# Own-row buffers, weight-piece order and the last row tile of an eight-core attention and ternary-FFN layer

### Which function is being tuned?

```python
# x: (2, 4096, 2048); causal attention with 16 heads and 4 key-value heads
x = layernorm(x + attention(x, w_dq, w_uq, w_dkv, w_ukv) @ w_o)
xq = int8_round_per_row(x)                       # 127 / max|x| of the row
h  = relu(xq @ ternary(w_up))**2                 # w_up 4096 x 2048
y  = int8_round_per_row(h) @ ternary(w_down)     # w_down 2048 x 4096
out = layernorm(x + y)
# ternary(w): round(w / mean|w|) clipped to -1..1, times mean|w|
```

### What does the change do?

Tile 6's x rows get a buffer of their own (`y1_6`, in space that `hmx` and `idenf` use later), so their load is no longer behind a store; tile 7's x rows are loaded once tile 4 is stored. The first write of `hmx` takes the place of its memset and waits for tile 6's store. Four up pieces stand two places sooner in the stream, `wint(0)` to `wint(5)` stand one tile sooner or in place of the up stage, and the weight sums on ScalarE end with tile 4. Tile 6 is turned before the last block of tile 7. In the last column block tile 6 is finished before tile 7 is begun, and tile 7 is normed in quarters by VectorE and ScalarE and stored in four parts.

```diff
@@ -102,8 +102,8 @@
 
 for k in range(48, 64):
     STREAM.append(("ws", k))
-    if k in (53, 56, 59, 62):
-        STREAM.append(("wf", (k - 53) // 3))
+    if k in (51, 54, 57, 60):
+        STREAM.append(("wf", (k - 51) // 3))
 STREAM += [("wf", k) for k in range(4, NPC)]
 SLOT, LAND, PRIOR = {}, {}, {}
 _uses, _user = [0] * 6, [None] * 6
@@ -230,7 +230,7 @@
         y2 = [at(f"y2_{t}", D, F32, R_Y + 8192 * t) for t in range(4)]
         y2 += [at(f"y2_{t + 4}", D, F32, R_Q + 8192 * t) for t in range(4)]
         yt = [at(f"yt{i}", D, F32, R_K + 16384 + 8192 * i) for i in range(2)]
-        y1 = y2[0:4] + [yt[t % 2] for t in range(4)]
+        y1 = y2[0:4] + [yt[0], yt[1], at("y1_6", D, F32, R_I + 8192), yt[0]]
         xqA = at("xqA", OWN * D, BF16, R_Q)
         xqT = [xqA[:, t * D:(t + 1) * D] for t in range(OWN)]
 
@@ -261,6 +261,7 @@
         dn1536 = small("dn1536", 1)
         sc = small("sc", 48)
         mv = small("mv", OWN * 2)
+        off7 = small("off7", 1)
         mv1 = small("mv1", OWN * 2)
         bst = small("bst", OWN * 24)
         bst1 = bst
@@ -319,8 +320,9 @@
         def order(oc):
 
             if oc == 3:
-                for p_ in range(4):
+                for p_ in range(3):
                     yield from ((2 * p_, 0), (2 * p_ + 1, 0), (2 * p_, 1), (2 * p_ + 1, 1))
+                yield from ((6, 0), (6, 1), (7, 0), (7, 1))
             else:
                 for half in range(2):
                     for q in range(OWN):
@@ -388,12 +390,18 @@
                     piece(item)
                 residual(4)
                 residual(5)
+                residual(6)
                 for item in STREAM[N5 + 6:]:
                     piece(item)
-                for t in range(OWN):
+                for t in range(OWN - 1):
                     s.wait_ge(dve4_, c("dve", "out", t))
                     s.dma_start(out=out_own[t * P:(t + 1) * P, :], in_=y2[t][:]).then_inc(out_stored, 16)
-                s.wait_ge(out_stored, 16 * OWN)
+
+                for k in range(2):
+                    s.wait_ge(dve4_, c("dve", "out7", k))
+                    s.dma_start(out=out_own[7 * P:8 * P, k * 512:(k + 1) * 512], in_=y2[7][:, k * 512:(k + 1) * 512]
+                                ).then_inc(out_stored, 16)
+                s.wait_ge(out_stored, 16 * (OWN + 3))
 
             @blk.gpsimd
             def _(p):
@@ -457,20 +465,19 @@
                         p.wait_ge(pe4_, c("pe", "w", n - 8))
                     elif n == 4:
                         p.wait_ge(dve3, c("dve3", "xq", 7))
-                        p.wait_ge(spilled[2], 16)
+                        p.wait_ge(spilled[1], 16)
                         p.wait_ge(spilled[3], 16)
                     p.wait_ge(dve4_, c("dve", "wint", n))
                     p.tensor_scalar(wq[n % 8][:], ringi[SLOT[("wf", n)]][:], 1.0, -1.0,
                                     op0=ALU.min, op1=ALU.max).then_inc(pool4_, 1)
                     c.up("pool", "wq", n)
 
-                for t in range(2, 6):
-                    clip(t - 2)
-                    if t >= 4:
-
-                        p.wait_ge(spilled[t - 4], 16)
-                        p.dma_start(out=y1[t + 2][:], in_=x_own[(t + 2) * P:(t + 3) * P, :]
-                                    ).then_inc(xres_landed[t + 2], 16)
+                for n in range(4):
+                    clip(n)
+
+                p.wait_ge(spilled[0], 16)
+                p.wait_ge(dve3, c("dve3", "xq", 4))
+                p.dma_start(out=y1[7][:], in_=x_own[7 * P:8 * P, :]).then_inc(xres_landed[7], 16)
 
                 for n in range(4, NPC):
                     clip(n)
@@ -767,6 +774,8 @@
                             c.up("pe3", "su")
                         if k == 0 and t >= 2:
                             xturn(t - 2)
+                        elif k == 2 and t == 7:
+                            xturn(6)
 
 
                 def up(ic, b, half):
@@ -888,9 +897,7 @@
                     for half in range(2):
                         for b in range(4):
                             up(ic, b, half)
-                            if ic == 0 and half == 0 and b == 0:
-                                xturn(6)
-                            elif ic == 0 and half == 0 and b == 2:
+                            if ic == 0 and half == 0 and b == 2:
                                 xturn(7)
                             elif ic == 0 and half == 1 and b == 1:
                                 e.wait_ge(dve3, c("dve3", "wtd"))
@@ -1156,14 +1163,13 @@
                 done3(v.memset(dn1536[:], -1536.0))
                 v.wait_ge(act2, c("act2", "exp", len(PAIRS) - 1))
                 done3(v.tensor_copy(iden16[:], iden), "iden16")
-                v.wait_ge(pe2, c("pe2", "wunit", 63))
-                done3(v.tensor_copy(idenf[:], iden))
-                done3(v.memset(hmx[:], 0.0))
                 own3()
                 done3(v.tensor_reduce(wt[:, 0:1], wsum[:, 0:32], axis=AX.X, op=ALU.add), "wtu")
                 for t in range(OWN):
                     for k in range(4):
                         cols = y1[t][:, k * 512:(k + 1) * 512]
+                        if t == 7 and k == 3:
+                            xcopy(6)
                         v.wait_ge(pe3, c("pe3", "out", t, k))
                         v.wait_ge(xres_landed[t], 16)
                         done3(v.tensor_tensor(cols, bank(k), cols, op=ALU.add), "y", t, k)
@@ -1190,8 +1196,8 @@
                     done3(v.tensor_scalar(xq[t][:], y1[t][:], sc[:, 16 + t:17 + t], 1536.0, op0=ALU.mult, op1=ALU.add),
                           "xq", t)
                     done3(v.tensor_scalar(sq1[:, t:t + 1], sc[:, t:t + 1], supv[:], 1.0 / 127.0, op0=ALU.mult, op1=ALU.mult))
-                    for n in {2: (0,), 3: (1,), 4: (2,), 5: (3,)}.get(t, ()):
-                        wint(n)
+                    if 1 <= t <= 6:
+                        wint(t - 1)
                 own3()
                 done3(v.tensor_tensor(sq1[:], sq1[:], sq1[:], op=ALU.mult))
                 own3()
@@ -1210,7 +1216,10 @@
                     so_far = hmx[:, half * 512:(half + 1) * 512]
                     if ic or b:
                         v.wait_ge(dve4_, c("dve", "hmx", ic, b - 1, half) if b else c("dve", "hmx", ic - 1, 3, half))
-                    done(v.tensor_tensor(so_far, bnk, so_far, op=ALU.max), "hmx", ic, b, half)
+                        done(v.tensor_tensor(so_far, bnk, so_far, op=ALU.max), "hmx", ic, b, half)
+                    else:
+                        v.wait_ge(spilled[2], 16)
+                        done(v.tensor_scalar(so_far, bnk, 0.0, None, op0=ALU.max), "hmx", ic, b, half)
                     if (ic, b) == (7, 3):
                         c.at[("dve", "hmx", half)] = c.now("dve")
                     k = (ic * 4 + b) * 1024 + half * 512
@@ -1257,7 +1266,7 @@
                     done(v.bn_stats(bst[:, q * 24 + oc * 6:q * 24 + oc * 6 + 6], cols))
 
 
-                wint_at = {(0, 0): (4, 5), (0, 1): (6,), (0, 2): (7,), (7, 0): (32, 33), (7, 1): (34,), (7, 2): (35,), (7, 3): (36,)}
+                wint_at = {(0, 1): (6,), (0, 3): (7,), (7, 0): (32, 33), (7, 1): (34,), (7, 2): (35,), (7, 3): (36,)}
                 for ic in range(1, 7):
                     for k in range(4):
                         wint_at[ic, 2 * k] = (4 * (ic + 1) + k,)
@@ -1268,9 +1277,9 @@
                         if (ic, j) == (7, 4):
                             factors(0)
                         square(ic, j % 4, j // 4)
-                        if ic == 0 and j == 0:
-                            xcopy(6)
-                        elif ic == 0 and j == 2:
+                        if (ic, j) == (1, 0):
+                            done(v.tensor_copy(idenf[:], iden))
+                        if ic == 0 and j == 2:
                             xcopy(7)
                         elif ic == 0 and j == 5:
                             v.wait_ge(pe4_, c("pe", "sd"))
@@ -1316,8 +1325,12 @@
                                                  op0=ALU.add), "mv", q)
                             v.wait_ge(act4_, c("act", "rstd", q))
                             own()
-                            done(v.tensor_scalar(y2[q][:], y2[q][:], mv[:, q * 2:q * 2 + 1], mv[:, q * 2 + 1:q * 2 + 2],
-                                                 op0=ALU.subtract, op1=ALU.mult), "out", q)
+                            if q == 7:
+                                done(v.tensor_scalar(off7[:], mv[:, 14:15], mv[:, 15:16], -1.0, op0=ALU.mult, op1=ALU.mult), "off7")
+                            for k in range(2 if q == 7 else 1):
+                                cols = y2[q][:, k * 512:(k + 1) * 512] if q == 7 else y2[q][:]
+                                done(v.tensor_scalar(cols, cols, mv[:, q * 2:q * 2 + 1], mv[:, q * 2 + 1:q * 2 + 2],
+                                                     op0=ALU.subtract, op1=ALU.mult), *(("out7", k) if q == 7 else ("out", q)))
 
             @blk.scalar
             def _(a):
```

(12 more changed lines are left out.)

### What does the profiler show before the change?

One profiled execution on the slowest core, in us unless ns is written; L12 is line 12 of the kernel. 1 busy time (PEld: TensorE's weight loads), 2 busy tenths in 40 slices (PEclk: granted clock), 3 DMA queues, 4 the chain that ended last, 5 costly groups with the idle time before them and its releaser, 6 DMA issues.

```text
span 1081.4 us, 16669 instructions; the slowest of 8 cores (1070.9 to 1081.4 us)
## 1 busy us (share of the span) xinstructions
PE 965.9 (89%) x5177; PEld 467.3 (43%) x5248; DVE 690.5 (64%) x992; ACT 472.1 (44%) x539; POOL 287.0 (27%) x173
## 2 busy tenths in 40 slices
PE   1688768898999999999999969999999999999996
PEld 1566643333433333334444434444444444444442
DVE  0389867687767666635887765555557998442444
ACT  1056656788998999993323211111111552000000
POOL 2677543122222222200011032222224213422200
PEclk9899979999999999999999989999999999999999
DMA  9999901889799989749579743444446815844033
GB/s 279 338 337 329 338 35 53 257 262 317 257 308 300 302 274 323 270 156 291 177 214 308 251 161 117 156 151 145 148 147 222 270 58 167 262 154 152 34 156 156
DMA packets 33201, 233.34 MB, mean 216 GB/s; under 512 B 3680, under 2 KB 4832, under 8 KB 5088
## 3 DMA queue, kind: packets, MB, share of 16 engines
q1 hardware_dynamic: 30384, 220.22, 61.7%
q10 hardware_dynamic: 2448, 9.96, 2.7%
q0 software_dynamic: 288, 2.10, 0.6%
HBM read 219.69 MB, written 12.58 MB: 215 GB/s over the span
## 4 chain that ended last, share of the span: by engine, by line
PE 70%; DMA 11%; DVE 8%; issue 5%; ACT 3%; POOL 2%; SPq 0%; DVEq 0%; ACTq 0%; POOLq 0%
PE ps L789 19%; PE ps L876 15%; PE ps L619 11%; PE ps L643 9%; DMA ring<-x_pc 7%; PE ps L742 5%; PE ps L846 4%; PE ps L659 3%; ACT e L1411 2%; DMA yt<-x_own 1%; DVE ring L1141 1%; DMA x_dram<-yt 1%; POOL xT L409 1%; DMA ring<-w_pc 1%; PE ps L499 1%
## 5 line engine op out<-in xcount | busy, mean ns | idle before, releaser
L1411 ACT ACTIVATE e<-ps,negB 128x1024 bf16<-128x1024 f32 (+2 forms) x288 | 289.0, 1040 | 39.5 <-PE ps L619 27.8
L463 POOL TENSOR_SCALAR wq<-ring 128x2048 bf16<-128x2048 int32 x64 | 129.0, 2025 | 431.4 <-DVE ring L1141 243.3
L789 PE MATMUL ps<-xqA,wq 128*128 128x512 bf16 x1024 | 223.2, 380 | 1.7 <-POOL wq L463 1.7
L619 PE MATMUL ps<-q,kf 128*128 128x512 bf16 (+3 forms) x561 | 163.1, 364 | 17.7 <-ACT e L1411 11.9
L876 PE MATMUL ps<-wq,hT 128*128 128x512 bf16 x753 | 165.1, 379 | 0.8
L643 PE MATMUL ps<-e,zt 128*128 128x512 bf16 (+3 forms) x564 | 160.8, 365 | 4.1 <-ACT e L1411 3.1
L789 PEld LDWEIGHTS ps<-xqA,wq 128*128 128x128 bf16 x1024 | 100.3, 98 | 122.5 <-issue 3.5
L452 POOL CAST wob<-ring 128x2048 bf16<-128x2048 f32 x32 | 61.0, 1908 | 226.3 <-DMA ring<-wo_pc 112.5
L1472 ACT ACTIVATE rl<-ps 128x512 f32<-128x512 f32 x64 | 38.2, 597 | 183.1 <-PE ps L789 164.2
L876 PEld LDWEIGHTS ps<-wq,hT 128*128 128x128 bf16 x768 | 75.1, 98 | 90.6
L742 PE MATMUL ps<-wp,q 128*128 128x512 bf16 x501 | 112.6, 383 | 1.1 <-DVE yt L1169 0.6
(11 more groups left out here) (158 smaller groups left out, 1034.0 us busy)
## 6 DMA issues: line engine op xcount, KB each, us to landing
ring<-w_pc SPq DMA_DIRECT2D x128, 1024.0 KB, 7.2
ring<-x_pc SPq DMA_DIRECT2D x32, 1024.0 KB, 13.8
ring<-wo_pc SPq DMA_DIRECT2D x32, 1024.0 KB, 9.8
out_own<-y SPq DMA_DIRECT2D x8, 1024.0 KB, 3.9
y<-x_own SPq DMA_DIRECT2D x4, 1024.0 KB, 8.3
x_dram<-yt ACTq DMA_DIRECT2D x4, 1024.0 KB, 10.9
y<-x_dram ACTq DMA_DIRECT2D x4, 1024.0 KB, 10.1
yt<-x_own SPq DMA_DIRECT2D x2, 1024.0 KB, 24.3
```

The lines of the kernel that those rows point to most:

```text
L463: p.tensor_scalar(wq[n % 8][:], ringi[SLOT[("wf", n)]][:], 1.0, -1.0, op0=ALU.min, op1=ALU.max).then_inc(pool4_, 1)
L619: i = e.matmul(ps[:, at0 + o_:at0 + o_ + w], Kf[:, ko:ko + P], rhs, start=True, stop=not p_.diag)
L789: i = e.matmul(bank(bnk), wq[n % 8][:, k % 4 * 512 + b * P:k % 4 * 512 + (b + 1) * P], ap3(xqA, half * 4 * D + k * P, [[OWN * D, P], [D, 4 ...
L1411: a.activation(E[k % 3][:, 0:p_.width], ps[:, at0:at0 + p_.width], AF.Exp, scale=CSC, bias=negB[:, p_.n:p_.n + 1]).then_inc(act2, 1)
```

### How long did it take before?

| what | value |
|---|---|
| time, median of 3 | 1085.01 us |
| the profiled execution: its own time, and its span | 1083.23 us, 1081.4 us |
| spans of the 8 cores | 1070.9 to 1081.4 us (core 4 the slowest) |
| TensorE busy, core 4 | 965.9 us, 89% of the span |
| TensorE, 541 to 581 us: busy of 40.0 us | 39.79 us |
| TensorE, 581 to 645 us: busy of 64.0 us, core 4 (other cores) | 51.88 us (53.28 to 57.66 us) |
| TensorE, 645 to 833 us: busy of 188.0 us | 187.80 us |
| DMA share, 581 to 596 and 596 to 614 us | 0.98 and 0.94 |
| TensorE's turnings of two successive tiles, start | 551.56 and 566.26 us |
| one 1 MB store of `out_own`, issue to landing, median | 3.9 us |

### Did it help?

The kernel now needs 0.51% less time.

| | before | after |
|---|---|---|
| median | 1084.51 us (1083.64 to 1085.35, 4 runs) | 1078.75 us (1076.13 to 1080.0, 4 runs) |
| ratio | | 0.9949, 95% interval 0.9934 to 0.9964 |
| profiled execution: time, span | 1083.23 us, 1081.4 us | 1078.66 us, 1077.0 us |
| spans of the cores | 1070.9 to 1081.4 us | 1071.0 to 1077.0 us |

What follows compares the result with a forecast made beforehand. The prediction took TensorE to bound the kernel around the change, standing for tiles 6 and 7 whose x rows come late. It summed 9 us on the slowest core and 2 us at the end to 11 us: 1074 us, range 1069.5 to 1080.5.

Steps and rivals of the forecast that it cites:

- What bounds: Around the change TensorE bounds, standing between 581 and 637 us because VectorE's first adds of tiles 6 and 7 await x rows.
- VectorE starts tile 7 about 7.5 us sooner: With tile 6's x rows there, VectorE starts tile 7 about 602.5 us, 7.5 us sooner than 610.00.
- The risk it named: Tile 4's store and tile 7's load come some 12 us later than counted, giving 1088 us; a smaller part likely.
- TensorE waits 2 us for tile 5's copies: Before turning tile 6 TensorE waits some 2 us; the up product's second half starts near 626.5 us, saving 10.5 us on core 4.
- the prediction's path: On core 4 TensorE ends the output layer near 610.5 us, three up groups at 621 us, starts the second half near 626.5 us.
- Other cores gain 2 to 3 us less than core 4: Cores 1, 2 and 5 stood 2 to 3 us less in this stretch, so the slowest core gains about 9 us.
- Tile 7's chain starts 0.8 us sooner at the end: At the kernel's end tile 7's chain starts 0.8 us sooner, since tile 6 is out of VectorE's way.
- The quarters land 1.2 us sooner: At the end, tile 7's 1.35 us norm and 4.4 us store become quarters, the last landing perhaps 1.2 us sooner.

### Why was the prediction right in kind and too large?

The main cause of the measured 5.8 us is that tile 6's x rows have a buffer of their own. Before, VectorE could not start tiles 6 and 7 until a store had freed the shared buffer and the x rows had landed in it; tile 7 started 29.0 us behind the turning of tile 4, and after the change 21.6 us. With the buffer and the edits that make room for it alone the kernel took 1079.7 us against 1084.6 us of its own runs of before (ratio 0.9941, interval 0.9904 to 0.9978); with all the rest of the change and only the buffer taken back it took 1093.9 us, slower than before (ratio 1.0082, interval 1.0043 to 1.012), in part since the moved weight sums then hold up the x rows. The prediction has 11 us and the measured gain is about half of it: the kind of gain is right, and one term is almost twice too large.

The steps of the prediction:

- What bounds: TensorE, standing for tiles 6 and 7, whose x rows come late. Right.
- VectorE starts tile 7 about 7.5 us sooner: right in size, as far as the start of the stretch is taken off. The prediction has 602.5 us with the turning of tile 4 at 580.97 us, a distance of 21.5 us; measured 21.6 us. The risk it named, that tile 4's store comes behind all weight sums and tile 7's rows land too late, was real up to the last step: on core 4 the store went out 3.8 us ahead of the turning of tile 4, where it was 13.6 us ahead before, and the rows were still there when VectorE came to them.
- TensorE waits 2 us for tile 5's copies, runs to the second half and starts it 10.5 us sooner on core 4: this is the term that was mis-sized. The stretch behind the turning of tile 4 is 5.5 us shorter there. The second half starts 48.9 us behind that turning, not 45.5 us, and its first matmuls are slow as well. Three things were missing. The wait ahead of tile 6's turning (2.65 us) drops TensorE's granted clock to 0.50, which costs 1.5 us on core 4 and delays the rounding of tile 7 by as much; on core 5 it does not, and everything behind it comes 1.5 us sooner. An operation of 8 columns on VectorE takes 1.77 us instead of 0.17 us beside a clip on GpSimd, and lengthens the wait for tile 7's copy from 1.18 to 2.84 us, by 1.66 us. And that wait drops the clock again: 8.75 us for 32 matmuls that take 7.07 us. Together 1.5 + 1.7 + 1.7 = 4.9 us of the 5.0 us that are missing. On the one core of the changed kernel with tile 7 stored whole on which none of the three happened, the second half starts 45.7 us behind the turning: there the prediction's path came out.
- The lost part was to be had. It was neither TensorE's nor VectorE's work but VectorE's order: with the copy of tile 5 placed ahead of a weight piece, and that of tile 7 ahead of two squares, the waits fall from 5.5 to under 1 us, no matmul of the stretch runs at half clock, and the time is 1069.8 us, 9.3 us below that of the changed kernel with tile 7 stored whole, which ran beside it (7.9 us by the stretch). The prediction left both copies in their place and priced the first by the wait alone.
- Other cores gain 2 to 3 us less than core 4, so 9 us of 10.5 us: not borne out as it stands. The three it names, 1, 2 and 5, gained 4.8, 1.3 and 5.3 us in the stretch, core 4 5.5 us: 0.2 to 4.2 us less. Core 5 owes its 5.3 us in part to the clock that did not fall; core 7 gained 0.1 us, since it had waited least before. Which core is slowest is set by when it leaves attention (575.9 to 582.7 us over the cores of both kernels). There the two profiled executions differ by up to 4.2 us on one core, in either direction, and their medians by 0.2 us. The slowest core after came to the stretch 1.7 us later than the slowest before; nothing in the runs ties that to the change.
- Tile 7's chain starts 0.8 us sooner at the end, since tile 6 is out of its way: right, 0.7 us on core 4. The quarters land 1.2 us sooner: wrong, they give nothing. The prediction took the time of a store to shrink with its bytes; the last quarter is ready 1.83 us after the scale, where a whole tile takes 1.35 us, and lands in 3.3 us or more where 1 MB takes 3.9 us. From the scale to the end of the span it is 5.8 us with quarters and 5.6 us with a whole tile, both on core 4. With tile 7 stored whole and the new order kept, the tail is 8.62 to 8.72 us against 8.70 to 9.80 us.
- The rest of the change, the weight pieces and sums sooner and tile 6 turned ahead of tile 7's last block, was not priced by itself. It gave nothing as it stands. With the buffer alone the median stretch is 55.5 us; with all of the change it is 57.6 us, and 56.9 us in the kernel with tile 7 stored whole. TensorE stands about as long in both (5.0 and 5.5 us of waits), but the waits of the change make two stretches of slow matmuls on most cores and those of the buffer alone only one. In the whole kernel's time this can't be told apart (ratios 0.9941 and 0.9949, from different sets of runs), as the new tail order gives some back and the noise is larger. With the two copies moved, the same arrangement is the best of all that ran; whether the old arrangement with early copies would do as well was not tried.

### What carries over to other kernels?

When the longest wait of the bounding engine is taken out, look at once for the next engine's order behind it: here the buffer moved the limit from a transfer to VectorE's queue, and two small copies that TensorE waits for stood behind work that was less urgent. Price a wait of a few microseconds of TensorE with the slow matmuls that may stand behind it, here 1.5 us on top of 2.7 us and 1.7 us on top of 2.8 us. Look at what a tiny operation on the chain runs beside: here one of 0.17 us took 1.77 us by a start 0.14 us too late. And cut a last transfer into pieces only if the last piece is issued sooner: a quarter of the bytes took 2.4 to 3.3 us where the whole took 3.9 us.

### What did the runs show of the hardware?

- After the change's first wait (2.62 to 3.25 us) the granted clock fell to 0.50 (the 1.2 GHz level) on seven cores, and on core 5 a wait of 2.65 us left it at full (the turning 1.05 us, the next 16 matmuls 3.62 us). In the changed kernel with tile 7 stored whole, waits of 2.61 to 3.03 us left it at full on four cores and others of 2.62 to 3.28 us dropped it on four. In the kernel before, a wait of 2.45 us left it full on core 4 and one of 2.60 us dropped it on core 1. So whether a wait of this length costs 1.4 to 2.9 us more is not fixed by its length. The Trainium skill, "TensorE: Matmul & The Clock Gate", section "What's actually happening", describes two levels, half clock as the default and full clock as released by activity; the traces here show only these two, and that the loss differs between cores agrees with its remark that the point of change varies from run to run.
- A VectorE operation on 128x8 took 1.77 us beside a GpSimd clip of 128x2048 that had begun 0.14 us before it, and 0.17 us where the clip began 0.01 us after it (core 3 of the kernel with tile 7 stored whole) or 1.9 us after it (the kernel before).
- A 256 KB store took 2.4 to 2.9 us from SyncE and 3.3 to 4.2 us from ScalarE at the end of the kernel (medians of two, over the cores), a 1 MB store 3.9 us. The four small stores were under way together, so the runs don't show whether the engine or its later turn makes the difference.
